# Mamba-2 layer: output product in three rounded fp32r products instead of one fp32 product

**Profile.** How to read it: one execution, slowest core, us unless ns; L and a number is a source line. 1 busy time by engine, 2 the same in 40 slices (tenths; PEclk the granted TensorE clock), 3 DMA queues, 4 the chain that set the end, 5 groups by cost and what they waited for, 6 DMA issues and landing times.

```text
span 2022.0 us, 27149 instructions
## 1 busy us (share of the span) xinstructions
PE 1966.4 (97%) x9904; PEld 1387.5 (69%) x9904; DVE 1539.6 (76%) x2210; ACT 956.4 (47%) x1327; POOL 577.2 (29%) x508
## 2 busy tenths in 40 slices
PE   6999989999999999999999999999999999999987
PEld 4777766766666666776666677767677777666754
DVE  4877536878787878778787878787878787787876
ACT  2433346454544545454545554544545454554431
POOL 6654633222222222222222222222222222222200
PEclk9999999999999999999999999999999999999999
DMA  2222342142323223232323242323223232323220
GB/s 84 74 68 63 125 149 79 46 123 58 116 55 95 81 69 103 69 113 69 108 64 113 74 150 79 113 74 101 71 77 99 78 109 79 113 77 105 79 64 21
DMA packets 84995, 176.38 MB, mean 87 GB/s; under 512 B 13936, under 2 KB 20208, under 8 KB 84736
## 3 DMA queue, kind: packets, MB, share of 16 engines
q1 hardware_dynamic: 59904, 108.06, 18.1%
q10 hardware_dynamic: 24960, 66.60, 11.0%
HBM read 164.39 MB, written 10.22 MB: 86 GB/s over the span
## 4 chain that ended last, share of the span: by engine, by line
PE 89%; issue 5%; DVE 2%; POOL 1%; ACT 1%; DMA 0%; ACTq 0%; PEld 0%; SPq 0%; POOLq 0%; DVEq 0%; PEldq 0%
PE bank L907 39%; PE bank L999 20%; PE bank L960 5%; PE bank L938 5%; PE bank L925 5%; PE bank L632 3%; PE bank L605 3%; PE bank L967 3%; PE bank L950 3%; PE bank L591 1%; PE bank L991 1%; POOL wxp L277 0%; PE bank L675 0%; DVE conv L1252 0%; POOL hmp L287 0%
## 5 line engine op out<-in xcount | busy, mean ns | idle before, releaser
L907 PE MATMUL bank<-xnp,wxp 128*128 128x512 f32 x3432 | 865.8, 405 | 10.6 <-DVE conv L1252 7.9
L907 PEld LDWEIGHTS bank<-xnp,wxp 128*128 128x128 f32 x3432 | 637.7, 189 | 161.2 <-POOL wxp L1194 13.5
L1194 POOL TENSOR_TENSOR wxp<-wxs,wxp 128x512 fp32r<-128x512 f32 x286 | 382.1, 1339 | 1161.0 <-ACT wxp L1079 1161.0
L999 PE MATMUL bank<-wos,gT 128*128 128x512 f32 x1024 | 451.8, 594 | 2.6 <-DVE gT L1329 2.6
L1252 DVE SCALAR_TENSOR_TENSOR conv<-bank,cws,conv 128x509 f32<-128x509 f32 (+2 forms) x480 | 358.0, 746 | 11.3
L999 PEld LDWEIGHTS bank<-wos,gT 128*128 128x128 f32 x1024 | 190.2, 191 | 218.2 <-issue 215.4
L1086 ACT ACTIVATE conv<-bank,cbs,cws 128x512 f32<-128x512 f32 x160 | 124.1, 776 | 324.9 <-PE bank L907 317.7
L1079 ACT ACTIVATE wxp<-wxs 128x512 fp32r<-128x512 f32 x286 | 178.0, 622 | 3.9 <-DMA wxs<-wp 3.9
L1356 DVE SCALAR_TENSOR_TENSOR M<-M,gb 128x1024 f32<-128x1024 f32 x128 | 169.3, 1323 | 7.1
L1094 ACT ACTIVATE gT<-bank 128x512 f32<-128x512 f32 x128 | 76.4, 596 | 200.9 <-PE bank L907 200.2
L1288 DVE TENSOR_TENSOR S<-bank,S 128x1024 f32<-128x1024 f32 x48 | 58.8, 1224 | 114.8 <-PE bank L938 114.8
(11 more groups left out here) (148 smaller groups left out, 2098.4 us busy)
## 6 DMA issues: line engine op xcount, KB each, us to landing
wxs<-wp SPq DMA_DIRECT2D x288, 256.0 KB, 2.7
wos<-wout ACTq DMA_DIRECT2D x64, 512.0 KB, 5.6
ecs<-ecs_scratch ACTq DMA_DIRECT2D x112, 256.0 KB, 4.1
wxs<-w SPq DMA_DIRECT2D x56, 256.0 KB, 2.6
state_scratch<-S SPq DMA_DIRECT2D x8, 512.0 KB, 2.9
S<-state_scratch SPq DMA_DIRECT2D x8, 512.0 KB, 3.7
out<-acc SPq DMA_DIRECT2D x8, 256.0 KB, 3.2
tab_scratch<-tabs ACTq DMA_DIRECT2D x2, 768.0 KB, 5.0
```

The lines of the kernel that those rows point to most:

```text
L907: last = pe.matmul(bank(k), wxp[:, k % 2, a, kk, :], xnp[:, half, b, kk, :], start=kk == 0 and a + b == 0, stop=kk == KT - 1 and a == 1)
L999: last = pe.matmul(Y[:, 512:512 + HID], gT[u % 2][:, t, tokens(q)], wos[:, t, :], start=t == 0, stop=t == XT - 1)
L1194: pool.tensor_tensor(wxp[:, k % 2, 1], wxs[:, k % AHEAD], wxp[:, k % 2, 0], ALU.subtract).then_inc(w_lo, 1)
```

**Old kernel.**

| what | value |
|---|---|
| time, median of 3 runs | 2024.61 us (2022.78 to 2026.48) |
| profiled execution, time | 2023.72 us |
| profiled execution, span | 2022.0 us |
| TensorE (PE) busy | 1966.4 us, 97% |
| VectorE (DVE) busy | 1539.6 us, 76% |
| ScalarE (ACT) busy | 956.4 us, 47% |
| GpSimd (POOL) busy | 577.2 us, 29% |
| chain that ended last, share of TensorE | 89% |
| DMA queues q1 and q10, share of 16 engines | 18.1% and 11.0% |
| mean granted clock of TensorE | 0.99 |

**Reference program.**

```python
zxbcdt = hidden_states @ in_proj_w.T              # gate z, x, B, C, dt
xBC = silu(conv(xBC) + conv_b)                    # 4 taps, each channel by itself
...
y = (Y_diag + Y_off).reshape(b, l, NH, HD) + D[None, None, :, None] * x   # scan, then the skip term
y = y * silu(gate)
yg = y.reshape(b, l, G, GROUP_SIZE)               # groups of 1024 channels
var = jnp.mean(yg * yg, axis=-1, keepdims=True)
y = (yg * rsqrt(var + EPS)).reshape(b, l, DIN) * norm_w
return y @ out_proj_w.T                           # [1024, 8192] @ [8192, 512]
...
x = x + attn(layernorm(x)) + ffn(layernorm(x))
```

**Patch.**

- The output weights of a group are scaled by norm_w, split into a rounded part and a remainder once, and both are written to HBM scratch: group 0 in the prologue, groups 1 to 7 during the first-half units, two 128x512 slices in a cell. Each unit loads both parts (2 MB each).
- The gated output of a cell is split as well: ScalarE copies the rounded part, GpSimd subtracts. TensorE runs 24 fp32r matmuls for a cell where it ran 8 fp32 ones.
- The skip term D * x goes from VectorE to ScalarE (8 multiplications of 128x128), and GpSimd adds it to the decayed state term.
- To make room in SBUF the state is held once, the decay rows (ecs) have one buffer, the squares lie in xdt, and only one half of the normalized tokens is in SBUF: the other waits in HBM and is loaded between units 7 and 8.

```diff
 def project_out(q):
-    pe.wait_ge(y_d, done(q + 1))
+    y_out = Y[:, 512:512 + HID]
+    def low_weights():
+        for t in range(XT):
+            pe.wait_ge(d_wl[t * PIECES // XT], 16 * (u + 1))
+            last = pe.matmul(y_out, yh[:, t, :], wosl[:, t, :], start=False, stop=c == 0 and t == XT - 1)
+        return last
+    pe.wait_ge(y_hi, done(q + 1))
     for t in range(XT):
-        pe.wait_ge(wo_n, done(u * XT + t + 1))
-        last = pe.matmul(Y[:, 512:512 + HID], gT[u % 2][:, t, tokens(q)], wos[:, t, :],
-                         start=t == 0, stop=t == XT - 1)
+        pe.wait_ge(d_wh[t * PIECES // XT], 16 * (u + 1))
+        pe.matmul(y_out, yh[:, t, :], wosh[:, t, :], start=t == 0, stop=False)
+    if c:
+        low_weights()
+    pe.wait_ge(y_lo, done(q + 1))
+    for t in range(XT):
+        last = pe.matmul(y_out, yl[:, t, :], wosh[:, t, :], start=False, stop=c > 0 and t == XT - 1)
+    if c == 0:
+        last = low_weights()
     last.then_inc(o_mm, 1)
...
+def high_y(q):                                                     # ScalarE
+    act.wait_ge(y_d, done(q + 1))
+    act.wait_ge(o_mm, done(q))
+    act.activation(yh[:], gT[u % 2][:, :, tokens(q)], ACT.Copy).then_inc(y_hi, 1)
+def skip(q):                                                       # ScalarE, was VectorE
+    act.wait_ge(y_d, done(q))
+    for t in range(XT):
+        last = act.activation(ya[:, t, :], xT[u % 2][:, 2 + t, tokens(q)], ACT.Copy, scale=dch[:, g, t:t + 1])
+    last.then_inc(skip_d, 1)
+def refine(n):                                                     # ScalarE
+    act.wait_ge(d_raw, 16 * (n + 1))
+    act.activation(stage[:], stage[:], ACT.Copy, scale=nws[:, n // XT, n % XT:n % XT + 1]).then_inc(st_sc, 1)
+    act.wait_ge(st_sc, n + 1)
+    act.activation(stagh[:], stage[:], ACT.Copy).then_inc(st_hi, 1)
...
+def join(q):                                                       # GpSimd
+    pool.wait_ge(u1_d, done(q + 1))
+    pool.wait_ge(skip_d, done(q + 1))
...
+        pool.tensor_tensor(ya[:], ya[:], ecs[:], ALU.add).then_inc(u2_d, 1)
+def low_y(q):                                                      # GpSimd
+    pool.wait_ge(y_hi, done(q + 1))
+    pool.wait_ge(o_mm, done(q))
+    pool.tensor_tensor(yl[:], gT[u % 2][:, :, tokens(q)], yh[:], ALU.subtract).then_inc(y_lo, 1)
+def rest_of(n):                                                    # GpSimd
+    pool.wait_ge(st_hi, n + 1)
+    pool.tensor_tensor(stage[:].bitcast(F32R), stage[:], stagh[:], ALU.subtract).then_inc(st_lo, 1)
...
+def fetch(n):                                                      # SyncE
+    sp.wait_ge(d_st, 32 * n)
+    sp.dma_start(stage[:], wout[n // XT][:, n % XT]).then_inc(d_raw, 16)
+def keep(n):                                                       # SyncE
+    sp.wait_ge(st_lo, n + 1)
+    sp.dma_start(whi_dram[n // XT][:, n % XT], stagh[:].bitcast(F32)).then_inc(d_st, 16)
+    sp.dma_start(wlo_dram[n // XT][:, n % XT], stage[:]).then_inc(d_st, 16)
...
+    if two:
+        fetch(two[0])
     for i, k in enumerate(tiles_of(q)):
         load_tile(k + AHEAD)
+        if two and i == 1:
+            keep(two[0])
+            fetch(two[1])
+        if two and i == 3:
+            keep(two[1])
+    if G * TILES - 1 in tiles_of(q):
+        other_half()                                               # four loads of 512 KB, each after its block is free
...
 def scale_state(q):                                                # VectorE
-    dve.wait_ge(yo_mm, done(q))
-    dve.tensor_tensor(heads(S[:, (q + 1) % 2]), heads(S[:, q % 2]), ...)
+    dve.wait_ge(yo_mm, done(q + 1))
+    dve.tensor_tensor(heads(S), heads(S), ...)
```

More of the change, by code:

```diff
@@ L46 @@
 PERM = 16
+OUTW = 12
 TABS = 3
@@ L220, in prologue, with split @@
         spare = banks[3][:, TH + TH // 2:]
+        def split(half):
+            return xnq if half else xnp
         def residual(t):
@@ L264, in sync @@
                 sp.dma_start(wxs[:, i % AHEAD], source(i)).then_inc(d_f[i % AHEAD], 16)
+                if i == 12:
+                    sp.wait_ge(s_split, 2)
+                    sp.dma_start(xn_dram, xnq[:].bitcast(F32)).then_inc(d_saved, 16)
+                if i == 2 * OUTW:
+                    sp.dma_start(stage[:], wout[0][:, 0]).then_inc(d_raw, 16)
+                n = i // 2 - OUTW - 2
+                if 0 <= n < XT and i % 2 == 0:
+                    sp.wait_ge(st_lo, n + 1)
+                    sp.dma_start(whi_dram[0][:, n], stagh[:].bitcast(F32)).then_inc(d_st, 16)
+                    sp.dma_start(wlo_dram[0][:, n], stage[:]).then_inc(d_st, 16)
+                if 0 <= n < XT - 1 and i % 2 == 1:
+                    sp.wait_ge(d_st, 32 * (n + 1))
+                    sp.dma_start(stage[:], wout[0][:, n + 1]).then_inc(d_raw, 16)
             for k in range(AHEAD):
@@ L399, in scalar @@
                     high(0)
-                act.activation(xnp[:, half, 0], (xn1 if half else xnz)[:], ACT.Copy).then_inc(s_part, 1)
+                act.activation(split(half)[:, 0], (xn1 if half else xnz)[:], ACT.Copy).then_inc(s_part, 1)
             high(1)
@@ L604, in inward @@
                     for a, b in ((0, 0), (0, 1), (1, 0)):
-                        last = pe.matmul(halfbank(n), wxp[:, i % 2, a, kk, :], xnp[:, half, b, kk, :],
+                        last = pe.matmul(halfbank(n), wxp[:, i % 2, a, kk, :], split(half)[:, b, kk, :],
                                          start=kk == 0 and a + b == 0, stop=kk == KT - 1 and a == 1)
@@ L746, in scan @@
         d_cs, d_state_in, d_spill = (sem(x) for x in ("d_cs", "d_state_in", "d_spill"))
-        d_wo = [sem(f"d_wo{n}") for n in range(PIECES)]
+        d_wh = [sem(f"d_wh{n}") for n in range(PIECES)]
+        d_wl = [sem(f"d_wl{n}") for n in range(PIECES)]
+        d_xn = [sem(f"d_xn{n}") for n in range(KT)]
+        xn_free = sem("xn_free")
         d_out, d_acc_in = sem("d_out"), sem("d_acc_in")
-        d_ecs = [sem(f"d_ecs{p}") for p in range(2)]
+        d_ecs = sem("d_ecs")
         d_tab = [sem(f"d_tab{p}") for p in range(2)]
@@ L805, in spreads, with squares, slices @@
         def spreads(q):
-            return sum(not fresh(p) for p in range(q % 2, q + 1, 2))
+            return sum(not fresh(p) for p in range(q + 1))
+        def squares(q):
+            return xdt[:, q % 2].rearrange("p (t i) -> p t i", t=XT)
+        def slices(q):
+            u, half, g, c = place(q)
+            if half or g + 1 == G:
+                return []
+            return [(g + 1) * XT + 2 * c + r for r in range(2)]
         def dead(q):
@@ L876, in sync @@
                     load_tab(u + 1)
-                if c == CH - 2 and half and g + 1 < G:
-                    load_state(u + 1)
                 if c == CH - 1 and half == 0:
                     spill(u)
-                    if g == G - 1:
-                        load_state(u + 1)
+                if c == CH - 1 and u + 1 < UNITS and u + 1 >= G:
+                    load_state(u + 1)
                 if q >= 2 and (q - 2) // CH == G - 1:
                     renew(q - 2)
+                two = slices(q)
+                if two:
+                    fetch(two[0])
                 for i, k in enumerate(tiles_of(q)):
                     load_tile(k + AHEAD)
+                    if two and i == 1:
[5 more added lines that the diff above has]
+                    other_half()
                 if q and (q - 1) // CH % G == G - 1:
@@ L905, in project @@
                 for kk in range(KT):
+                    if k == G * TILES:
+                        pe.wait_ge(d_xn[kk], 16)
                     for a, b in ((0, 0), (0, 1), (1, 0)):
-                        last = pe.matmul(bank(k), wxp[:, k % 2, a, kk, :], xnp[:, half, b, kk, :],
+                        last = pe.matmul(bank(k), wxp[:, k % 2, a, kk, :], xnp[:, b, kk, :],
                                          start=kk == 0 and a + b == 0, stop=kk == KT - 1 and a == 1)
+                    if k == G * TILES - 1 and kk < KT - 1:
+                        last.then_inc(xn_free, 1)
                 last.then_inc(t_mm, 1)
@@ L924, in from_state @@
                 for t in range(XT):
-                    last = pe.matmul(Z[:, t * P:(t + 1) * P], S[:, q % 2, t * P:(t + 1) * P], xT[u % 2][:, 1, tokens(q)],
+                    last = pe.matmul(Z[:, t * P:(t + 1) * P], S[:, t * P:(t + 1) * P], xT[u % 2][:, 1, tokens(q)],
                                      start=True, stop=True)
@@ L1048, in scalar @@
         def scalar(act):
-            for s in (tap_d, silu_d, z_d, e_a, e_b, y_sq, wo_n):
+            for s in (tap_d, silu_d, z_d, e_a, e_b, y_sq, y_hi, skip_d):
                 act.sem_inc(s, CREDIT)
@@ L1126, in square @@
                 act.wait_ge(y_s, done(q))
[L1127 to L1132, removed]
-            act.wait_ge(left, 1)
[L1135 to L1139, removed]
+                act.activation(squares(q), gT[u % 2][:, :, tokens(q)], ACT.Square).then_inc(y_sq, 1)
+            def high_y(q):
```

(78 more changed lines are left out.)

120 lines of the change are left out of this document (81 added, 39 removed).

**Forecast.** TensorE, busy 97% of the span, was taken to bound the kernel, so its savings should come out of the end time: 2024.6 - 83 saved + 21 of costs = 1963 us; predicted 1962 us, range 1938 to 1998.

**After the run.** The edit saved 1.8% of the run time.

The changed kernel takes 1988.34 us (median of 4 runs, 1983.69 to 1990.84) against 2023.73 us for the kernel before on the same chip (4 runs): a ratio of 0.9821, 95% interval 0.9803 to 0.9839. That is 35.4 us less. The profiled execution after has a span of 1982.0 us, 40.0 us under that of before (2022.0 us).

The account below looks back on a forecast made before the run.

Parts of the forecast that it names:

- The forecast saving of the product: Output product in each cell: 5.5 to 5.8 us instead of 7.06, saving 70 to 95 us over 64 cells, most likely 83.
- VectorE's relief: Cells: VectorE loses the skip term; the forecast counted no saving for it, only what TensorE saves.
- the costs: Prologue 5 us, token reload 6 us, first-half short waits 10 us, little in the last cells; together 21 us.
- Short waits in the first half: First-half cells: SyncE's queue stops for the weight slices before it loads projection tiles, costing 10 us.
- The reload of the tokens: Between the halves: reloading the normalized tokens costs 6 us.
- The prologue: Prologue, where GpSimd already holds TensorE up: a cost of 5 us.
- The last unit: Last cells: little cost, since they wait on VectorE's accumulation as before.
- GpSimd's longer order: All cells: with join and remainders added, GpSimd's fixed order may hold back a projection's remainder; GpSimd under 60% busy.
- the way to end slower: Slice chain holds first-half projection tiles, GpSimd's order stalls all cells: about 2 us a cell, 2045 us; chance of slower 0.06.

**Why the prediction was right in its direction and too generous in its size.**

The prediction was 1962 us with a range of 1938 to 1998; measured were 1988.34 us. The kernel became faster by 35.4 us (ratio 0.9821, 0.9803 to 0.9839) where about 62 us were forecast.

**The main cause, shown.** TensorE sets the pace, and the output product costs it 1.27 us less in each cell: 28 cells of the second half take 716.99 us where they took 752.59, with TensorE busy without a break in both. With the product alone put back to fp32 and everything else of the change left in, that stretch takes 752.59 us again, and the kernel 2044.84 us, slower than before the change. The forecast saving of the product, 83 us over 64 cells from the distance between fp32r passes in the projection (0.227 us) and between fp32 passes (0.43 us), was right: 1.27 x 64 = 81 us, with the 1.27 us measured in the second half.

The Trainium skill, "FP8 and Floating Point Precision", TensorE Precision Notes, says that true FP32 takes 4 passes through the array. The trace agrees: one block of the fp32 product takes two recorded passes of 0.43 us, 0.86 us, 3.8 times the 0.227 us of an fp32r pass.

**That VectorE's relief is no part of the gain** was right. With the fp32 product put back VectorE still had 50 us less to do in that stretch, and not 0.01 us was won.

**The step that was too small: the costs, 21 us in the prediction, 41 us by the trace.** It also took saving and costs as independent. With the product alone put back to fp32, all the other parts of the change cost about 22 us, and with the shorter product 41 us. That 22 us lies so near the forecast 21 us is luck: 14 us of the 22 were lost in the one unit in which the tokens are reloaded, which was to cost 6 us.

- Short waits in the first half, put at 10 us: 26 us (2.2 in unit 0, 23.7 in units 1 to 6). The prediction named SyncE's queue, which stops for a weight slice before it loads projection tiles. The trace shows this path: in units 1 to 6 SyncE stood 394 us for GpSimd's slice remainders and 116 us for stores to land, and ScalarE waited 68.8 us for projection tiles and never for a slice. So the mechanism was right and its size wrong. The size hangs on the product itself: with the fp32 product put back SyncE stood as long (408 and 113 us), yet the six units lost 4.5 us, since the longer cell still hid the late tiles. Nor does the order in the queue settle it alone. With the slices' loads and stores moved behind the tile loads, the tiles came in time, but the slices' own loads were late: ScalarE waited 111.7 us for them, TensorE 43.1 us for the exponential behind them, and the kernel took 2017.86 us. A slice goes through one staging buffer: load, two ScalarE steps, GpSimd, two stores, and only then the next load. From the median rows (load 3.3 us, ScalarE 0.71 and 0.63, GpSimd 1.29, store 2.5) I estimate 8.4 us for a trip without any waiting, or 17 us for the two in a cell of 25.6 us; the waits of all its members for each other have to fit in the rest. With the same work and the same HBM traffic, but not tied to each other, the six units took 614.48 us, exactly what they took without any slice, and the kernel 1955.54 us. That shows that the ties cost the time. It doesn't show how much is SyncE's stopping and how much the single buffer.
- The reload of the tokens, put at 6 us with no working beside it: 14.4 us for the unit in which the halves change, of which 13 us went with the reload. As an estimate, 2 MB at the 394 GB/s that the DMA engines moved from 1079 to 1083 us would take 5.3 us. But the reload shared the engines with 2 MB of output weights and went out about 3 us late behind a slice's store; in the runs without slices, or with the slices untied, the unit was about 6 us shorter. After the first wait the granted clock of TensorE stood at 0.50 for most of the stretch in which it took the blocks up: three matmuls of a block took 1.62 us, where three took 0.94 us at the full clock (from 539.43 us on).
- The prologue, put at 5 us: 2.8 us won, beyond the product of the first cell. The prologue did get 4.4 us longer, with 3.1 us more of waiting for GpSimd (7.8 us before, 10.9 after). But TensorE had stood idle at the start of the scan before, and now did so 4.8 us less, and its first projections ran 2.4 us faster at a higher clock. The prediction left out that an idle stretch behind the prologue could take the loss up.
- The last unit, put at little: 3.8 us, in the profiled execution; the other kernels' traces show this unit at 75.9 to 81.9 us, so the figure is loose. It has no projections, so the product waits for the rounded copy of the gated output from ScalarE (4.8 us in 3 waits).

**GpSimd's longer order** was a part of the way to end slower, about 2 us a cell together with the slices' chain. In units 8 to 14 of the second half, where the join and the remainder of the gated output run beside the projections, TensorE has no idle time at all, so GpSimd's order held nothing there. The same holds for units 1 to 6 once the slices' work was untied.

**What stays open.** The account by stretches is of one profiled execution, 40.0 us shorter than that of before; the medians lie 35.4 us apart, and the 5 us between are not explained. The wait rows and the gaps of TensorE in units 1 to 6 show some 16 us of the 23.7; the rest I could not put to single rows, since matmul ends are modelled and a short wait hides in them. How much of the 26 us a second staging buffer, or a queue of its own for the slices, would give back was not tried, and the runs with the slices' work untied left out the slices' traffic into SBUF.

**What to carry to other kernels.**

Where TensorE has no idle time, three fp32r passes in place of an fp32 product were worth what the distance between passes in the trace says, 81 us for the 83 us forecast; spend the care on the work that feeds them. A faster step uncovers waits that the slower one hid: the same weight slices cost 4.5 us in six units beside the long product and 23.7 us beside the short one, so price a side job against the cell that the change leaves. A side job that goes round a ring of engines through one buffer (load, compute, store, load again) can cost little work and much waiting. Here, moving its transfers to a later place in the queue moved the stall to another engine and made it longer. Measure such a job by keeping the work and the traffic and taking the ties away, each in a run of its own.

**What the runs showed of the hardware.**

In the output product an fp32r pass of 512 columns with its own weight load took 0.218 to 0.234 us (eight of them took 1.74 to 1.87 us), about the 0.227 us of a pass in the projection.

GpSimd's 128x512 subtraction takes 1.29 us at the median, but up to 2.3 us where VectorE multiplies two SBUF tiles at the same time (2.27 us from 522.29 us on in the changed kernel, beside VectorE's gate product). VectorE's state scaling, also of two SBUF tiles, took 1.22 us each time before the change; in the changed kernel the median of the 48 was 2.07 us and the longest 3.12 us, and the 31 that were lengthened all ran beside work of GpSimd. The Trainium skill, "SBUF — State Buffer", Who interferes with whom, says that a VectorE instruction with two SBUF inputs contends with a GpSimd instruction that reads SBUF; the rows agree. By itself this cost nothing: with such lengthened operations in it (GpSimd up to 2.3 us) the run of the slices' work without transfers kept TensorE busy for 614.47 of 614.47 us. In the changed kernel it added a little to the waits of units 1 to 6: 5 of TensorE's 24 waits for the projections' remainder ended on a lengthened subtraction, and these 5 come to 1.9 us of 14.9 us.

After TensorE had stood idle for 4.7 us at the change of halves its granted clock was 0.50 from 1079 to 1087 us, 1.2 of its 2.4 GHz, with two more idle stretches of 3.2 and 2.1 us there. It was 0.70 from 1087 to 1091 us and 1.00 again from 1091 us on, while the projections ran without a break.
